# Keys rotated on GpSimd instead of VectorE in both projection stages

### What is the reference?

```python
uv = silu(xn @ uv_w.T)
u, v, base = uv[..., :E], uv[..., E:2 * E], uv[..., 2 * E:]        # E = 512, base 128 wide
base = base[:, :, None, :] * gamma[None, None] + beta              # gamma, beta: 2 x 128
base = _rope_seq(base)                                             # x1*cos - x2*sin, x2*cos + x1*sin
q, k = base[:, :, 0], base[:, :, 1]
qk = einsum('bis,bjs->bij', q, k) + w_rel[idx]
out = u * einsum('bij,bje->bie', square(relu(qk / sqrt_s)), v)
```

### What does the change do?

GpSimd gets a function `rotate_keys`, which computes the key's half of VectorE's `rotate`: two tensor_scalar and three tensor_tensor operations on tiles of 128x512 for each block, with a semaphore of its own between its steps. In the first stage GpSimd makes the factors of blocks 0 and 1, then in turn the factors of a block and the keys of the block two before. In the second stage the keys stand between the factors, the scatters and `post_rstd`, and the scatters are divided at other places.

```diff
+                def rotate_keys(n):
+                    cols = slice(n % NBB * BLK, (n % NBB + 1) * BLK)
+                    k0, k1 = [part[:, cols] for part in k_parts]
+                    step = Steps(pool, Z["pool_k_step"], n * 2)
+                    pool.wait_ge(Z["proj_taken"], N_GROUPS * n + TB + 1 + AHEAD)
+                    pool.wait_ge(Z["rope_loaded"], 32 * n + 32)
+                    pool.tensor_scalar(k0, base[:, 0, :], gam[:, 1:2], bet[:, 1:2], ALU.mult, ALU.add)
+                    step.then(pool.tensor_scalar(k1, base[:, 1, :], gam[:, 3:4], bet[:, 3:4], ALU.mult, ALU.add))
+                    pool.tensor_tensor(k0, k0, cos_blk, ALU.mult)
+                    step.then(pool.tensor_tensor(k1, k1, sin_blk, ALU.mult))
+                    pool.tensor_tensor(k0, k0, k1, ALU.add).then_inc(Z["k_ready"], 1)
...
+                norm_factors(0)
+                norm_factors(1)
                 for n in range(NBB):
-                    norm_factors(n)
+                    if n + 2 < NBB:
+                        norm_factors(n + 2)
+                    rotate_keys(n)
                 for bt in range(BATCH):
                     first = bt * NBB
                     if bt > 0:
                         B = first - 1
                         scatter(B - 2, 9, 13)
                         norm_factors(first + 2)
-                        scatter(B - 2, 13, 18)
+                        rotate_keys(first)
+                        scatter(B - 2, 13, 16)
                         norm_factors(first + 3)
-                        scatter(B - 2, 18, 22)
+                        rotate_keys(first + 1)
+                        scatter(B - 2, 16, 19)
                         post_rstd(B, 0)
+                        rotate_keys(first + 2)
+                        scatter(B - 2, 19, 22)
+                        post_rstd(B, 1)
                         scatter(B - 2, 22, ALL)
-                        post_rstd(B, 1)
+                        rotate_keys(first + 3)
                         rows_rstd(B, 0)
...
                     dve.tensor_scalar(q0, base[:, 0, :], gam[:, 0:1], bet[:, 0:1], ALU.mult, ALU.add)
-                    dve.tensor_scalar(q1, base[:, 1, :], gam[:, 2:3], bet[:, 2:3], ALU.mult, ALU.add)
-                    dve.tensor_scalar(k0, base[:, 0, :], gam[:, 1:2], bet[:, 1:2], ALU.mult, ALU.add)
-                    step.then(dve.tensor_scalar(k1, base[:, 1, :], gam[:, 3:4], bet[:, 3:4], ALU.mult, ALU.add))
+                    step.then(dve.tensor_scalar(q1, base[:, 1, :], gam[:, 2:3], bet[:, 2:3], ALU.mult, ALU.add))
                     dve.tensor_tensor(q0, q0, cos_blk, ALU.mult)
-                    dve.tensor_tensor(q1, q1, sin_blk, ALU.mult)
-                    dve.tensor_tensor(k0, k0, cos_blk, ALU.mult)
-                    step.then(dve.tensor_tensor(k1, k1, sin_blk, ALU.mult))
+                    step.then(dve.tensor_tensor(q1, q1, sin_blk, ALU.mult))
                     dve.tensor_tensor(q0, q0, q1, ALU.add).then_inc(Z["q_ready"], 1)
-                    dve.tensor_tensor(k0, k0, k1, ALU.add).then_inc(Z["k_ready"], 1)
```

More of the change, by code:

```diff
@@ L241, in gau_moe_sandwich @@
                 gated_hi biased xres_loaded stats2_ready rstd2_ready dve_ln_step pool_ln_step
-                dve_q_step dve_sum_step dve_norm_step pool_post_step pool_rows_step filled
+                dve_q_step pool_k_step dve_sum_step dve_norm_step pool_post_step pool_rows_step filled
                 rstd3_ready rows_normed half_turned half_hi half_lo logits_ready logits_kept logits_turned sigmoid_ready chosen_ready
@@ L1055, in rotate @@
                     q0, q1 = [part[:, cols] for part in q_parts]
-                    k0, k1 = [part[:, cols] for part in k_parts]
                     step = Steps(dve, Z["dve_q_step"], n * 2)
```

### What did one profiled run look like?

One profiled execution on the slowest core, in us unless ns is written; L12 is line 12 of the kernel. 1 busy time (PEld: TensorE's weight loads), 2 busy tenths in 40 slices (PEclk: granted clock), 3 DMA queues, 4 the chain that ended last, 5 costly groups with the idle time before them and its releaser, 6 DMA issues. The chain is left out here.

```text
span 1191.5 us, 21741 instructions
## 1 busy us (share of the span) xinstructions
PE 1091.7 (92%) x5802; PEld 917.9 (77%) x5802; DVE 764.0 (64%) x2030; ACT 760.8 (64%) x1502; POOL 552.4 (46%) x660
## 2 busy tenths in 40 slices
PE   3999999998999999999999889589999999998586
PEld 3778888877887788888778777489999999998232
DVE  4962354655569743646455756268888888887397
ACT  3766646554657666475546466179999999998022
POOL 3300010453437015363624576337777777777254
PEclk9999999999999999999999999789999999999699
DMA  5457101032224494140312632289999999995797
GB/s 174 142 189 235 36 1 57 16 118 84 76 78 171 155 324 161 47 155 36 130 75 80 211 131 110 91 293 328 318 328 327 317 324 323 329 329 206 307 417 276
DMA packets 79615, 223.57 MB, mean 188 GB/s; under 512 B 13730, under 2 KB 35618, under 8 KB 76962
## 3 DMA queue, kind: packets, MB, share of 16 engines
q1 hardware_dynamic: 53042, 146.11, 36.7%
q0 software_dynamic: 20736, 62.94, 13.3%
q10 hardware_dynamic: 5776, 13.76, 3.0%
HBM read 143.08 MB, written 96.89 MB: 201 GB/s over the span
## 5 line engine op out<-in xcount | busy, mean ns | idle before, releaser
L1554 POOL DMA_INDIRECT y_scratch<-y_out,y_index x240 | 235.4, 981 | 110.9 <-ACT y_out L1656 61.7
L1143 DVE TENSOR_TENSOR s_pairs<-s_f,s_pairs 128x512 fp32r<-128x512 f32 x128 | 88.6, 692 | 218.4 <-ACT s_pairs L832 217.0
L25 PE MATMUL bank<-s_pairs,v_hi 128*128 128x512 f32 x512 | 206.3, 403 | 15.5 <-DVE s_pairs L1143 8.8
L452 POOL DMA_INDIRECT rows_scratch<-token_rows,row_index x168 | 172.2, 1025 | 87.2 <-issue 44.9
L27 PE MATMUL bank<-s_pairs,v_lo 128*128 128x512 f32 x512 | 202.4, 395 | 0.0
L26 PE MATMUL bank<-s_pairs,v_hi 128*128 128x512 f32 x512 | 201.3, 393 | 0.0
L826 ACT ACTIVATE s_f<-bank,last_bias 128x512 f32<-128x512 f32 x120 | 82.5, 687 | 181.0 <-PE bank L27 180.9
L25 PEld LDWEIGHTS bank<-s_pairs,v_hi 128*128 128x128 f32 x512 | 97.0, 190 | 41.5 <-issue 15.3
L25 PE MATMUL bank<-uT_hi,w_up_hi 128*128 128x384 f32 x320 | 116.3, 363 | 1.9 <-DVE w_up_lo L1696 1.2
L27 PEld LDWEIGHTS bank<-s_pairs,v_lo 128*128 128x128 f32 x512 | 96.8, 189 | 22.2
L26 PEld LDWEIGHTS bank<-s_pairs,v_hi 128*128 128x128 f32 x512 | 97.1, 190 | 19.8
(11 more groups left out here) (288 smaller groups left out, 2705.8 us busy)
## 6 DMA issues: line engine op xcount, KB each, us to landing
x_rows<-rows_scratch SPq DMA_DIRECT2D x81, 480.0 KB, 4.8
w_raw<-in_expert_w SPq DMA_DIRECT2D x81, 384.0 KB
y_in<-y_scratch SPq DMA_DIRECT2D x16, 1536.0 KB, 19.9
rows_scratch<-in_fill_rows SPq DMA_DIRECT2D x32, 480.0 KB, 11.7
u_scratch<-u_blk ACTq DMA_DIRECT2D x8, 1024.0 KB, 4.2
u_blk<-u_scratch SPq DMA_DIRECT2D x8, 1024.0 KB, 4.8
x_res<-in_x SPq DMA_DIRECT2D x9, 512.0 KB, 4.5
x_scratch<-x_res SPq DMA_DIRECT2D x8, 512.0 KB, 2.9
```

Source lines behind the costliest of these rows:

```text
L25: pe.matmul(out, w[0], x[0], start=first, stop=False)
L452: pool.indirect_dma_start(rows_dram, bass.IndirectOffsetOnAxis(ap=row_index[slot(B)][:, t, c:c + 1], axis=0), token_rows[slot(B)][:, t, :] ...
L1143: dve.tensor_tensor(s_lo[j % 2], s_f32[:, j % 2, :], s_hi[j % 2].bitcast(F32), ALU.subtract).then_inc(Z["s_lo_ready"], 1)
L1554: pool.indirect_dma_start(y_dram, bass.IndirectOffsetOnAxis(ap=y_index[k][:, t:t + 1], axis=0), y_out[k][:, t, :], None).then_inc(M[scatte ...
```

### What were the times without the change?

| | before |
|---|---|
| time, median of 3 runs | 1191.03 us (1190.65 to 1192.99) |
| profiled execution: time, span | 1193.37 us, 1191.5 us |
| TensorE busy | 1091.7 us (92%) |
| VectorE busy | 764.0 us (64%) |
| ScalarE busy | 760.8 us (64%) |
| GpSimd busy | 552.4 us (46%) |
| indirect DMAs issued by `scatter` | 168 and 24, 1.0 us each |
| granted TensorE clock, mean | 0.974 |

### Did it help?

New time over old: 1.0192, so slower.

The changed kernel takes 1215.99 us (median of 4 runs, 1215.3 to 1217.56), against 1192.01 us of the kernel before on the same chips (1190.65 to 1194.0): a ratio of 1.0192, 95% interval 1.0175 to 1.0209, or 24 us more. The profiled execution took 1215.3 us with a span of 1213.4 us, 21.9 us above the span before.

The account below looks back on a forecast made before the run. TensorE was taken to bound both projection stages, VectorE right behind, and TensorE to bound attention. A loss of 6 us in the second stage plus 2 us in the first, attention returning nothing, made 8 us: 1199 us, between 1192 and 1209.

Parts of the forecast that it names:

- The direction: Whole kernel: the change was predicted to make it slower, with chance 0.79, against 0.11 for the same and 0.1 for faster.
- four banks nearly cover ScalarE's stall: Second stage, block 4: ScalarE stands 4.7 us for the late key; four projection banks, about 1.4 us a group, nearly cover it.
- the ring of four projection banks: Projection stages: the banks hide 5.5 us of lateness; block 5's key, 9 us late, costs 3 to 4 us beyond that.
- The first stage was forecast at 2 us: First projection stage: no scatters, but keys 0 and 1 also stand behind factors, costing 2 us.
- The second stage was forecast at 6 us: Second projection stage: late factors and keys in blocks 4 and 5, with lag carried into later blocks, cost 6 us.
- The scatters: Second stage, GpSimd's queue: three scatters of 1.68 us each follow the rotation, so the next factors end near 376.7, not 373.7.
- The size of the rotation: GpSimd's five key operations: 6.3 us a block, twice VectorE's time, with 3.1 us as the lower bound.
- 12.5 us a stage of VectorE's time being freed: VectorE, projection stages: 3.1 us less work a block; could win back at most TensorE's 3.4 us idle between 350 and 400 us.
- The other side: GpSimd needs only 3.1 us a block, banks hide late keys, TensorE waits less: near 1188.5 us; chance of faster 0.1.

### Why was the prediction wrong?

The direction was right, and so was the late key behind GpSimd's factors. The size was not, since one step let the projection banks absorb what they could not: 8 us and at most 18 were forecast, 24 measured.

**The main cause.** In the first two blocks of each projection stage GpSimd has 5.7 us of factors and then 7.1 us of key rotation to do, one behind the other, from the moment at which the base and the statistics are there; before the change ScalarE rounded that key 8.1 to 8.3 us after the base. The key now comes 13.4 to 14.5 us after it. ScalarE's queue stands for it (5.17 and 7.18 us in the first stage, 5.10 and 8.21 in the second), and the next base, which that queue writes, comes late. Four intervals from base to base went from 13.9 to 15.3 us up to 19.1 to 20.3: 20.5 us together. With the change kept and only the statistics moved up, so that the factors were made before the base, the kernel took 1198.8 us instead of 1216.0. With GpSimd rotating only the keys of the other two blocks of a stage, where no factors stand in front, it took 1192.7, the same as before (ratio 1.0002). With GpSimd rotating only half of each key's columns it took 1209.1. With the key put ahead of the factors it took 1224.1: then TensorE waited 5.1 to 5.6 us for each of the four normalised inputs. So the cause is the sum of the two jobs in one queue, and not the key's place in it.

**The step that failed: four banks nearly cover ScalarE's stall.** The prediction had the key of the second stage's first block come 12.95 us after the base and a stall of 4.7 us; 13.4 and 5.10 were measured. It then let the ring of four projection banks absorb it, 5.5 us, afresh in each block. TensorE's waits between the two transposes of the first stage show what the banks did and what they could not do (in brackets the wait and what ended it):

```profile
46.66 0.50 PE L25 MATMUL bank<-pair,uv_w_hi 128*128 128x512 f32 x1 [1.00 <-ACT v_full L812]
48.78 0.50 PE L25 MATMUL bank<-pair,uv_w_hi 128*128 128x512 f32 x1 [0.46 <-ACT v_full L812]
51.28 0.50 PE L25 MATMUL bank<-pair,uv_w_hi 128*128 128x512 f32 x1 [0.83 <-ACT base L823]
59.62 1.09 PE L538 MATMUL bank<-ident,s_f 128*128 128x128 f32 x8 [2.48 <-DVE s_f L1057]
```

The same transposes in the kernel before:

```profile
55.32 1.09 PE L517 MATMUL bank<-ident,s_f 128*128 128x128 f32 x8 [0.47 <-DVE s_f L1036]
```

Of ScalarE's 5.17 us only 2.3 reached TensorE through full banks. But the late key also held up the last v tile, behind which VectorE takes the statistics, and so the next factors and the next normalised input: 2.5 us of waiting where it was 0.5. The forecast had no such way back. The ring lets TensorE run ahead once; it does nothing for a chain that closes on itself: last v tile, statistics, factors, rotation, ScalarE's rounding of the key, two more v tiles. That round takes 19.1 us where TensorE's work takes 13.9, so each such block costs the whole difference, 5.0 to 5.3 us. The first stage was forecast at 2 us; from the first base of one stage to that of the next 11.2 us were lost. The second stage was forecast at 6 us and lost 8.3.

**The scatters.** The prediction put most of the cost into the second stage, since three indirect DMAs stand in front of its later factors: 6 us of 8. The first stage has none of them, and its second interval grew by 5.1 us, against 5.0 in the second stage. GpSimd was even idle for 2.7 us ahead of those factors, waiting for statistics that VectorE could not make before the late key had passed. The scatters were not the cause.

**The size of the rotation.** 6.3 us was estimated for a key, as twice VectorE's time, and 7.1 measured. GpSimd takes 1.29 to 1.30 us for a 128x512 tensor_tensor while VectorE is idle, 1.9 times VectorE's 0.68, and 1.6 to 1.8 us beside a busy VectorE. The Trainium skill, page "GPSIMD Engine Reference", section "3.1 Elementwise — side-by-side cycle accounting", has the same ratio, 1.96, for 2048 elements; the trace agrees for the undisturbed operations only.

**What the prediction left out: the two engines slow each other.** It counted on 12.5 us a stage of VectorE's time being freed, with little use for them. They were not even freed: VectorE was busy for 768.4 us after and 764.0 before, because its operations beside a rotation are stretched (a tensor_tensor to as much as 1.78 instead of 0.68 us, the four normalising operations of a block to 2.15 instead of 1.39). With all keys left on VectorE and the same load on GpSimd for nothing in three blocks of each stage, the kernel took 1213.7 us. Of that loss 8.7 us lie in the first stage and are this effect, since VectorE's late statistics kept GpSimd waiting there; the 11.0 us of the second stage are in part GpSimd's own queue. In the changed kernel it is smaller. It makes the rotation longer by up to 1.6 us (7.1 against 5.5, the sum of the shortest time seen for each of the five operations), which is an estimate of what it adds to each of the four long intervals, 6 of their 20.5 us. The Trainium skill says in "GPSIMD Engine Reference", section "8. Key points", that GpSimd shares its SBUF interfaces with VectorE and contends with instructions that have two SBUF inputs or run in a 2-port mode; the trace agrees, with 0.68 us turned to 1.78.

**The other side that was named** (GpSimd no slower than VectorE, 3.1 us a block) did not occur.

**What stays open.** Earlier statistics alone gave the kernel before 3.2 us (1189.8), so against that control the change still costs 9 us. The trace of the changed kernel with earlier statistics shows 6.1 us more of it in the two stages than the control's, with waits of 1.8 and 2.6 us for the second keys, but it is the fastest of its six runs (1196.0 to 1201.4). The last interval of the first stage, from its last base into attention, is 1.9 us longer, with TensorE waiting 4.1 us for the first scores instead of 2.6 and then running at its lower clock; with GpSimd rotating only the last two keys of each stage that interval was 0.8 us shorter than before, so the rotation beside it is not enough to explain it. The changed kernel also lost 3.4 us behind the second stage, 0.8 of them before the end of attention; the variants lie between 0.3 us less and 4.3 us more than the kernel before there. None of these parts was taken apart.

### What carries over to other kernels?

An engine with idle time is a place for work only if the work fits between its input and its deadline, together with what already stands in that queue: here 5.7 and 7.1 us had to fit into 8.2, and GpSimd was idle for half of the kernel all the same. Follow a late result round until it meets its own start; if the circle goes through an in-order queue, buffers in front of another engine hide it once, and each turn costs the full excess. Before VectorE work goes to GpSimd, price it as measured there and not only by VectorE's time: here five operations of 3.1 us took 5.5 us at their shortest and 7.1 beside a busy VectorE, and VectorE's own two-input operations were stretched in that time.

### What did the hardware show that was not expected?

A tensor_tensor of VectorE that starts while one of GpSimd's key rotation runs ends 0.55 us after it. In the changed kernel, first GpSimd and then VectorE, both from their timelines:

```profile
40.26 1.80 POOL L430 TENSOR_TENSOR k_part<-k_part,rope 128x512 f32<-128x512 f32 x1
42.02 1.74 POOL L431 TENSOR_TENSOR k_part<-k_part,rope 128x512 f32<-128x512 f32 x1
43.84 1.62 POOL L432 TENSOR_TENSOR k_part<-k_part,k_part 128x512 f32<-128x512 f32 x1
```

```profile
40.84 1.77 DVE L1071 TENSOR_TENSOR v_lo<-v_full,v_hi 128x512 fp32r<-128x512 f32 x1
42.53 1.78 DVE L1091 TENSOR_TENSOR qT_lo<-q_part,qT_hi 128x512 fp32r<-128x512 f32 x1
46.15 0.69 DVE L1094 TENSOR_TENSOR kT_lo<-k_part,kT_hi 128x512 fp32r<-128x512 f32 x1 [1.84 <-ACT kT_hi L804]
```

GpSimd's first two end at 42.06 and 43.76, VectorE's at 42.61 and 44.31. In 21 such pairs of 128x512 operations in the projection stages, 15 of them in this kernel and 6 in the one whose GpSimd works on tiles that nobody needs, the distance is 0.54 to 0.56 us. It looks as if VectorE's operation stood until GpSimd's had ended; that is a reading of these times, and no run tested it. Both slow down: the same VectorE operation takes 0.69 us once GpSimd has stopped, and GpSimd's takes 1.3 us with VectorE idle.

TensorE's clock fell after waits of a few us. At the end of the first stage of the changed kernel it had little to do from 85 to 90 us (1.07 us busy, with a wait of 4.1 us for the first scores), and from 90 to 96 it was granted 0.50, the 1.2 GHz level, with single matmuls at 0.63 us instead of 0.39; before the change the wait was 2.6 us and the 5 us from 81 to 86 were granted 0.69, with six matmuls at the longer time or above instead of thirteen. The columns are as above:

```profile
85.00:90.00 5.00, 1.07 (x5) 0.55 (x3) 4.96 (x5) 4.11 (x7) 4.42 (x3) 0.92 0.51 210
90.00:96.00 6.00, 5.85 (x14) 4.68 (x15) 0.65 (x2) 0.00 (x0) 0.00 (x0) 0.50 0.86 301
```

Half the width is not half the time on GpSimd beside a busy VectorE: the five operations on 256 columns took 5.0 us in the first block, those on 512 columns 7.1. The shortest tensor_tensor seen was 0.73 us on 256 columns and 1.29 on 512, which is nearly half.
